# Warm-up work and kept blocks on TensorE, and 64 half-loaded rows sent to other partitions, in a two-layer feature kernel

**Profiler page.** The page is one execution under the profiler, slowest core; times in us unless marked ns, Lnnn a source line. Parts: engine busy times, 40 slices in busy tenths (PEclk is TensorE's granted clock), DMA queues, the critical chain, the costliest instruction groups (busy, mean ns, idle before and its releaser), DMA issues.

```text
span 109.7 us, 2657 instructions
## 1 busy us (share of the span) xinstructions
PE 52.9 (48%) x1236; PEld 44.6 (41%) x1236; DVE 91.7 (84%) x61; ACT 14.8 (13%) x20; POOL 8.1 (7%) x14
## 2 busy tenths in 40 slices
PE   0003920000039959000029995723989706998771
PEld 0004810000039958000029994702556305988550
DVE  0003599999999957989899999999999999999941
ACT  0404999900000000000000000010000000001000
POOL 8903000000000000000000000020000000001120
PEclk9999999999999999995555599679599985589999
DMA  3999999999999999999999999999999999999500
GB/s 71 388 432 466 418 426 455 418 440 448 388 455 426 431 440 396 446 418 411 422 422 418 417 429 420 426 417 429 412 412 411 412 406 405 397 396 387 166 4 1
DMA packets 6474, 42.20 MB, mean 385 GB/s; under 512 B 800, under 2 KB 2336, under 8 KB 4160
## 3 DMA queue, kind: packets, MB, share of 16 engines
q1 hardware_dynamic: 6368, 41.95, 92.4%
q10 hardware_dynamic: 96, 0.10, 0.3%
HBM read 42.04 MB, written 0.00 MB: 383 GB/s over the span
## 4 chain that ended last, share of the span: by engine, by line
DMA 53%; PE 25%; DVE 12%; SPq 4%; issue 3%; ACT 0%
DMA raw<-wfts 44%; PE acc L367 12%; PE acc L377 11%; DVE raw L304 9%; DMA raw<-bfts 9%; SPq L207 3%; DVE raw L313 3%; SPq L205 1%; PE p_x L403 0%; PE p_l1w L359 0%; PE p_x L410 0%; DVE mixed L327 0%; ACT b_sums L274 0%; PE p_y L417 0%; DVE y_out L335 0%
## 5 line engine op out<-in xcount | busy, mean ns | idle before, releaser
L313 DVE STREAM_TRANSPOSE raw<-raw 128x2560 f32<-128x2560 f32 x16 | 44.1, 2812 | 2.9 <-DMA raw<-wfts 2.9
L304 DVE STREAM_TRANSPOSE raw<-raw 128x2560 f32<-128x2560 f32 (+6 forms) x36 | 45.2, 1326 | 0.2 <-DMA raw<-bfts 0.2
L367 PE MATMUL acc<-raw,w_diag 128*32 128x128 f32 x640 | 23.9, 322 | 33.8 <-DVE raw L313 30.7
L367 PEld LDWEIGHTS acc<-raw,w_diag 128*32 128x32 f32 x640 | 22.4, 132 | 35.0 <-issue 21.2
L377 PE MATMUL acc<-raw,w_diag 128*32 128x128 f32 (+3 forms) x528 | 23.3, 339 | 10.0 <-DVE raw L304 8.9
L377 PEld LDWEIGHTS acc<-raw,w_diag 128*32 128x32 f32 x528 | 17.2, 127 | 15.8 <-DVE raw L304 10.5
L263 ACT COPY w_diag<-w_cols 32x640 f32<-32x640 f32 x8 | 10.4, 1349 | 0.2 <-DVE w_cols L288 0.2
L287 DVE COPY to_all<-small 32x128 f32<-32x128 f32 x1 | 0.2, 215 | 9.5 <-DMA small<-params 9.5
L272 ACT COPY w_sums<-acc 128x256 f32<-128x256 f32 x1 | 0.4, 372 | 49.9 <-PE acc L367 49.9
L342 PE MATMUL p_cols<-small,to_all 32*128 32x38 f32 x2 | 0.6, 402 | 9.9 <-DVE to_all L287 9.9
L236 POOL TENSOR_TENSOR mixed<-w_sums,mix 128x256 f32<-128x256 f32 x1 | 0.7, 724 | 62.0 <-ACT w_sums L272 62.0
(11 more groups left out here) (45 smaller groups left out, 14.4 us busy)
## 6 DMA issues: line engine op xcount, KB each, us to landing
raw<-wfts SPq DMA_DIRECT2D x7, 2560.0 KB, 30.7
raw<-bfts SPq DMA_DIRECT2D x9, 1280.0 KB, 21.1
raw<-bfts SPq DMA_DIRECT2D x6, 640.0 KB, 13.2
raw<-wfts SPq DMA_DIRECT2D x2, 1280.0 KB, 7.3
raw<-bfts SPq DMA_DIRECT2D x4, 480.0 KB, 16.7
raw<-bfts SPq DMA_DIRECT2D x4, 320.0 KB, 15.0
raw<-bfts SPq DMA_DIRECT2D x4, 240.0 KB, 12.2
raw<-bfts SPq DMA_DIRECT2D x4, 160.0 KB, 9.2
```

The lines of the kernel that those rows point to most:

```text
L304: return nc.vector.transpose(part, part)
L313: nc.vector.transpose(part, part).then_inc(rows_turned, 1)
L367: done = nc.tensor.matmul(acc[0][j * Q:(j + 1) * Q, group * HALF_T * Q:(group + 1) * HALF_T * Q], w_diag[:, b].rearrange("p q s o -> p (q ...
```

**Old kernel.**

- time, median of 3 (range): 111.09 us (110.99 to 111.12)
- time of the profiled execution, its span: 111.53 us, 109.7 us
- busy: VectorE, TensorE: 91.7 us (84%), 52.9 us (48%)
- data moved, mean rate: 42.20 MB, 385 GB/s
- granted TensorE clock, 93 to 96 us: 0.50
- granted TensorE clock, 99 to 106 us: 1.00
- VectorE's waits for loads of `wfts`: 2.9 us in 3 waits, the longest 1.82 us

**Task.**

```python
w = jnp.einsum('bf,of->bo', wfts, ft_w) + ft_b      # wfts: 1024 x 5120 f32, ft_w: 4 x 5120
b = jnp.einsum('bf,of->bo', bfts, ft_w) + ft_b      # bfts: 1024 x 5120 f32
acc = stm * jnp.concatenate([w, b], axis=1) + (1.0 - stm) * jnp.concatenate([b, w], axis=1)
l1_x = jnp.clip(acc, 0.0, 1.0)
l2_x = jnp.clip(jnp.einsum('bi,oi->bo', l1_x, l1_w) + l1_b, 0.0, 1.0)
return jnp.einsum('bi,oi->bo', l2_x, l2_w) + l2_b   # 1024 x 1
```

**Change tried.** In tile 0, the last 16 blocks (512 columns, 2 KB a row) are no longer loaded with the rest. The lower 64 rows of them come in eight loads of eight rows (every fourth partition), to their old place; the upper 64 rows come in eight such loads too, to partitions 0 to 63 of a new buffer `moved`. The old place of the upper rows is set to zero. Both parts are turned by themselves, and `moved` is multiplied with weights shifted by two groups.

The 24 blocks of six tiles that were multiplied ahead are no longer; a loop of 24 turns with two matmuls of 160 columns each runs in their place, its result unused. 32 blocks of the left halves wait for pieces of the tail (`KEPT`). In the small layers of the first 512 rows the four tiles stand side by side (one matmul each) instead of below each other (four each), and some of their matmuls come earlier.

```diff
+LOW, LOW_STEP = 8, 4
+LOW_BLOCKS = 16
+LOW_FIRST = BLOCKS - LOW_BLOCKS
+HALF_P = P // 2
+LOW_STARTS = [q * Q + r for q in range(HALF_P // Q) for r in range(LOW_STEP)]
+KEPT = ((1, 48, 8), (3, 56, 8), (4, 64, 8), (5, 72, 8))
-AHEAD_B, AHEAD_T = 24, 6
+WARM, WARM_T = 24, 5
...
+        low_part = slice(LOW_FIRST * Q, BLOCKS * Q)
...
-                part = slice(half * HALF_F, (half + 1) * HALF_F)
+                part = slice(half * HALF_F, HALF_F if half == 0 else LOW_FIRST * Q)
                 sp.dma_start(rows[0][:, 0, part], feats[0][:, 0, part]).then_inc(first_loaded[half], 16)
             for t in range(1, TILES):
                 sp.dma_start(rows[t // HALF_T][:, t % HALF_T], feats[0][:, t]).then_inc(row_loaded[t - 1], 16)
+                if t == 2:
+                    for p in LOW_STARTS:
+                        own = slice(p, p + (LOW - 1) * LOW_STEP + 1, LOW_STEP)
+                        sp.dma_start(rows[0][own, 0, low_part], feats[0][own, 0, low_part]).then_inc(low_loaded, 16)
+                if t == 3:
+                    for p in LOW_STARTS:
+                        own = slice(p, p + (LOW - 1) * LOW_STEP + 1, LOW_STEP)
+                        other = slice(HALF_P + p, HALF_P + p + (LOW - 1) * LOW_STEP + 1, LOW_STEP)
+                        sp.dma_start(moved[own], feats[0][other, 0, low_part]).then_inc(moved_loaded, 16)
...
+            nc.gpsimd.memset(rows[0][HALF_P:P, 0, low_part], 0.0).then_inc(upper_zeroed, 1)
...
+                if t == 2:
+                    dve.wait_ge(low_loaded, 16 * len(LOW_STARTS))
+                    part = rows[0][0:HALF_P, 0, low_part]
+                    nc.vector.transpose(part, part).then_inc(low_turned, 1)
+                if t == 3:
+                    dve.wait_ge(moved_loaded, 16 * len(LOW_STARTS))
+                    nc.vector.transpose(moved[:], moved[:]).then_inc(moved_turned, 1)
...
+            def multiply_moved():
+                weights = w_diag[0:HALF_P].rearrange("p b q s o -> p (b q s o)")
+                for b in range(LOW_FIRST, BLOCKS):
+                    j = b % NQ
+                    nc.tensor.matmul(acc[0][j * Q:(j + 1) * Q, 0:Q], weights[:, b * Q - Q // 2:b * Q + Q // 2],
+                                     moved[:, (b - LOW_FIRST) * Q:(b - LOW_FIRST + 1) * Q], start=False, stop=False)
...
+                if group == 0:
+                    pe.wait_ge(moved_turned, 1)
+                    multiply_moved()
...
-            pe.wait_ge(tiles_turned, AHEAD_T)
-            multiply(0, 0, AHEAD_B, 0, AHEAD_T)
+            pe.wait_ge(tiles_turned, WARM_T)
+            with pe.Fori(0, WARM):
+                for j in range(2):
+                    nc.tensor.matmul(p_y[1][j * Q:(j + 1) * Q, 0:WARM_T * Q],
+                                     w_diag[:, j].rearrange("p q s o -> p (q s o)"),
+                                     raw[0][:, 0:WARM_T, j * Q:(j + 1) * Q], start=True, stop=True)
             pe.wait_ge(tiles_turned, TILES)
-            multiply(0, AHEAD_B, HALF_B // 2 - AHEAD_B)
-            multiply(0, 0, AHEAD_B, AHEAD_T, TILES - AHEAD_T)
+            multiply(0, 0, HALF_B // 2)
             pe.wait_ge(tiles_turned, TILES + 1)
-            multiply(0, HALF_B // 2, HALF_B // 2).then_inc(unit_done, 1)
+            multiply(0, HALF_B // 2, KEPT[0][1] - HALF_B // 2)
+            for pieces, first, blocks in KEPT:
+                pe.wait_ge(tail_turned, pieces)
+                multiply(0, first, blocks)
+            pe.wait_ge(cols_ready, 1)
+            pe.wait_ge(w_mixed, 1)
+            add_groups(0)
+            pe.wait_ge(l1_ready, 1)
+            add_l1_bias_first()
```

More of the change, by code:

```diff
@@ L100, in evaluate @@
         raw = [sb(f"raw{s}", [P, TILES, HALF_F]) for s in range(SIDES)]
+        moved = sb("moved", [HALF_P, LOW_BLOCKS * Q])
         small = sb("small", [Q, S_END])
@@ L120, in evaluate @@
         b_sums = sb("b_sums", [P, N // 2])
[L121 to L126, removed]
+        x1_raw = sb("x1_raw", [Q, N // 2])
+        x2_raw = sb("x2_raw", [Q, N // 2])
+        y_raw = sb("y_raw", [NQ, N // 2])
+        x1 = [sb("x1_0", [Q, N // 2]), sb("x1_1", [P, GN])]
+        x2 = [sb("x2_0", [Q, N // 2]), sb("x2_1", [P, GN])]
+        y_out = [sb("y_out0", [NQ, N // 2]), sb("y_out1", [PAIRS, GN])]
         acc = [ps(f"acc{s}", [P, 512]) for s in range(SIDES)]
@@ L137, in evaluate @@
         first_loaded = [sem(f"first_loaded{half}") for half in range(2)]
+        low_loaded = sem("low_loaded")
+        moved_loaded = sem("moved_loaded")
+        upper_zeroed = sem("upper_zeroed")
+        low_turned = sem("low_turned")
+        moved_turned = sem("moved_turned")
         row_loaded = [sem(f"row_loaded{t}") for t in range(1, TILES)]
@@ L186, in evaluate @@
         halves = out.rearrange("(h b r) o -> h b (r o)", h=2, r=Q)
+        first_out = out.rearrange("(h t q r) o -> h q t (r o)", h=2, q=NQ, r=Q)[0]
         rows = [x[:].rearrange("p (t h) f -> p t (h f)", h=2) for x in raw]
         eye = small[:, S_EYE:S_EYE + Q]
+        low_part = slice(LOW_FIRST * Q, BLOCKS * Q)
         def repeat(part, times):
@@ L222, in _ @@
         def _(pool):
+            nc.gpsimd.memset(rows[0][HALF_P:P, 0, low_part], 0.0).then_inc(upper_zeroed, 1)
             nc.gpsimd.memset(one_row[:], 1.0).then_inc(row_set, 1)
             nc.gpsimd.memset(part_row[:], 1.0 / NQ).then_inc(row_set, 1)
+            pool.wait_ge(upper_zeroed, 1)
             nc.gpsimd.memset(w_diag[:], 0.0).then_inc(diag_zeroed, 1)
@@ L245, in _ @@
             pool.wait_ge(y_first_copied, 1)
-            nc.gpsimd.tensor_scalar(y_out[0][:], y_raw[:], cols[0:PAIRS, C_L2B:C_L2B + 1], None,
+            nc.gpsimd.tensor_scalar(y_out[0][:], y_raw[:], cols[0:NQ, C_L2B:C_L2B + 1], None,
                                     ALU.add).then_inc(y_first_ready, 1)
@@ L275, in _ @@
             act.wait_ge(x1_first_sum, 1)
-            nc.scalar.copy(x1_raw[:], p_x1[0][:, 0:GN]).then_inc(x1_first_copied, 1)
+            nc.scalar.copy(x1_raw[:], p_x1[0][0:Q, 0:N // 2]).then_inc(x1_first_copied, 1)
             act.wait_ge(x2_first_sum, 1)
-            nc.scalar.copy(x2_raw[:], p_x2[0][:, 0:GN]).then_inc(x2_first_copied, 1)
+            nc.scalar.copy(x2_raw[:], p_x2[0][0:Q, 0:N // 2]).then_inc(x2_first_copied, 1)
             act.wait_ge(y_first_sum, 1)
-            nc.scalar.copy(y_raw[:], p_y[0][0:PAIRS, 0:GN]).then_inc(y_first_copied, 1)
+            nc.scalar.copy(y_raw[:], p_y[0][0:NQ, 0:N // 2]).then_inc(y_first_copied, 1)
             act.wait_ge(y_first_ready, 1)
-            act.dma_start(halves[0], y_out[0][:]).then_inc(first_stored, 16)
+            act.dma_start(first_out, y_out[0][:].rearrange("q (t r) -> q t r", r=Q)).then_inc(first_stored, 16)
         @block.vector
@@ L311, in _ @@
                         dve.wait_ge(row_loaded[t - 1], 16)
-                    part = rows[t // HALF_T][:, t % HALF_T, half * HALF_F:(half + 1) * HALF_F]
+                    end = LOW_FIRST * Q if t == 0 and half == 1 else (half + 1) * HALF_F
+                    part = rows[t // HALF_T][:, t % HALF_T, half * HALF_F:end]
                     nc.vector.transpose(part, part).then_inc(rows_turned, 1)
+                if t == 2:
[5 more added lines that the diff above has]
+                    nc.vector.transpose(moved[:], moved[:]).then_inc(moved_turned, 1)
             for t in range(TILES):
@@ L356, in _, with add_l1_bias_first @@
                                  start=True, stop=False)
[L358 to L362, removed]
+            def add_l1_bias_first():
+                nc.tensor.matmul(p_x2[0][0:Q, 0:N // 2], l1b_all[:, 0:NQ].rearrange("k a m -> k (a m)"),
+                                 one_row[:, 0:N // 2], start=True, stop=False)
+            nc.tensor.matmul(p_x2[1][:, 0:GN], l1b_all[:].rearrange("k a m -> k (a m)"), one_row[:, 0:GN],
+                             start=True, stop=False)
             def multiply_rows(group, half):
@@ L382, in multiply, with add_groups_first, layer1_first, layer2_first @@
                 return done
+            def add_groups_first(side):
+                return nc.tensor.matmul(p_x1[0][0:Q, 0:N // 2], cols[:, C_SEL:C_SEL + Q], mixed[side][:, 0:N // 2],
+                                        start=side == 0, stop=side == 1)
+            def layer1_first():
+                return nc.tensor.matmul(p_x2[0][0:Q, 0:N // 2], l1_diag[0:Q, 0:NQ].rearrange("p q h -> p (q h)"),
+                                        x1[0][:], start=False, stop=True)
+            def layer2_first():
+                return nc.tensor.matmul(p_y[0][0:NQ, 0:N // 2], l2_diag[0:Q, 0:NQ], x2[0][:], start=True, stop=True)
+            def add_groups(side):
+                for g in range(GROUPS):
+                    t = HALF_T + g
+                    last = nc.tensor.matmul(p_x1[1][g * Q:(g + 1) * Q, 0:GN], cols[:, C_SEL:C_SEL + Q],
+                                            mixed[side][:, t * Q:(t + 1) * Q], start=side == 0, stop=side == 1)
+                return last
```

(32 more changed lines are left out.)

**Estimate beforehand.** It took VectorE's unbroken stretch from the last row tile, then TensorE's late tail, to bound the end. Earlier loads 0.4 us plus TensorE's tail 0.5 us: 111.1 less 0.9, about 110.2 us, range 109.5 to 111.1 us.

**Outcome.** The edit cost 1.1% of the run time.

The change makes the kernel slower: 112.46 us against 111.13 us (medians), ratio 1.0112, 95% interval [1.0099, 1.0125]. The median counts two disturbed executions that the ratio leaves out.

The account below looks back on a forecast made before the run.

Parts of the forecast that it names:

- from what I take to be the eight late engines and give them to the eight early ones: DMA transfers: moving 128 KB of rows, 16 KB each, between engine halves evens finishes some 1.7 us apart.
- Half of the lag has presumably grown by 54 us, so the last row tile lands 0.2 to 0.5 us earlier.: Last row tile, 54.01 us before: VectorE's unbroken stretch starts and ends 0.2 to 0.5 us earlier; with added turns, 0.4 us.
- The size of the burden: DMA engines: at 26 GB/s each, some 0.6 us less on one half, 0.6 us more on the other.
- The adverse case named in advance: Small loads exceed early engines' slack at 54 us, or slow loop turns delay TensorE: about 111.9 us; slower 0.13.
- Its other half: TensorE's warm-up loop: turns so slow that real work starts some 4 us late and never catches up; about 111.9 us.
- TensorE's backlog was to disappear: TensorE's tail: after the last turn only ten records remain, about 0.4 us instead of 0.95 us; 0.5 us gained.
- The clock: TensorE's first tail step: at full clock about 4.5 us instead of 7.06 us, mostly at a granted clock of 0.50.
- A later release of the first buffer: Rival: 32 added records in group 0 put TensorE's 3.59 us stall before the release, so loads start late; no chance given.

**Why the prediction was wrong.**

- **Forecast and outcome.** About 110.2 us was forecast, 0.9 us faster, with a 13% chance of slower; the kernel became 1.3 us slower (112.46 against 111.13 us).
- **The main cause.** Sixteen small loads of eight rows add about 1.05 us of delay to the eight DMA engines that carry them. TensorE's program is fetched in packets of 16 KB on the same engines, and two of these instruction fetches then fall on two of the eight and add some 1.5 us each. A load is complete when its last engine lands, so the first load of the tail (the right halves of `bfts`) is ready at 82.77 instead of 81.72 us, and the rest of the kernel follows it. The fourteen engines that were not hit twice had that load in place by 81.51 us: it takes both delays on one engine. The small loads with their two turns and the moved rows alone, with the old TensorE tail, took 112.28 us, ratio 1.0125; TensorE's half of the change alone 111.25 us, ratio 1.0013 [0.9993, 1.0034]. With three of four multiplications ahead of the tail left out, so that one fetch came before that load and missed the eight engines, the changed kernel had it at 81.45 us, and the kernel before, cut alike, at 81.25 us. The time of that cut form did not come back (113.03 us): a later fetch met one of the eight engines, and VectorE waited 1.16 us there. That two fetches met these engines in the changed kernel was read from its landings; no run placed a fetch by choice.
- **The step that failed** is that the moved rows take 16 KB each "from what I take to be the eight late engines and give them to the eight early ones". The trace did show half of the engines finishing 1.7 us late, but not which, and I took them for the eight that lose the rows. Before the change the 16 engines were level to 0.73 us when row tile 4 of `wfts` landed; the late ones arose one by one, each behind another instruction fetch. Two of the five fetches ahead of the tail went to engines that now carry the small loads, and an engine that is hit after it has been loaded cannot be evened by loading it.
- **"Half of the lag has presumably grown by 54 us, so the last row tile lands 0.2 to 0.5 us earlier."** It was ready 0.25 us earlier (53.76 against 54.01 us), but this was luck. The lag did not grow little by little: before the change two engines already had the whole 1.5 us by then, and after it the last engine was one that carries the small loads and had met no fetch yet. Both fetches on such engines, at 64.5 and 70.6 us, came behind it. The prediction treated VectorE's stretch from 54.01 us on as bound by its own work; it had almost no slack to the loads (a wait of 0.18 us at 81.74 us), and with them later it waited five times, 1.1 us in all.
- **The size of the burden.** 0.6 us less on one half and 0.6 us more on the other was expected, by bytes; at row tile 4 it was 0.7 us less and 1.05 us more. Some 0.4 us of the rise is not explained by bytes. The number of loads is not a likely source: two loads of 64 rows in place of the sixteen added 1.75 us (on all 16 engines), the sixteen 1.7 us (on eight). What both have in common is that they write to 64 partitions alone; no run separated that.
- **The adverse case named in advance** was that the sixteen small loads cost the early engines more than their slack at 54 us, with 111.9 us for it. It was near the cause but not it: at 54 us the loads were still early, and the loss came later, from the fetches, which the case did not have. Its other half, a loop that starts the real work too late, came about only in part: the multiplications ahead of the tail began at 82.76 instead of 75.99 us, but TensorE had caught up by the first tail step, which began right behind the turn that releases it (92.67 us).
- **TensorE's backlog was to disappear, for 0.5 us more.** The clock was right: the first tail step, forecast at 4.5 us, fell from 7.06 to 5.22 us with TensorE's half alone. The backlog at the end came from elsewhere. In that run TensorE stalled for 0.99 us up to 104.12 us, around a fetch at 101.7 us, and 30 matmuls still ran after 104.78 us; the last ended where it had. In the changed kernel itself VectorE's wait for the end of TensorE's tail fell only from 0.97 to 0.83 us. The prediction had seen that stall before the change (0.73 us near 102 us) and counted it as a part of the backlog that would go.
- **Rivals.** A later release of the first buffer (47.9 instead of 43.9 us) is not it: the loads behind it land without a gap, each 3.1 us after the one before from the first on, and with the release at 37.7 us, in the form with most multiplications left out, the changed kernel still took 113.03 us. The Trainium skill ("Runtime: NRT & Kernel Launch", Instruction fetch mechanics) says that programs are fetched in 16 KiB blocks of 256 instructions and that the cost of a block is mostly hidden; the block size agrees with the packets of the trace, the cost does not: stalls of 0.7 to 3.6 us on TensorE, and some 1.5 us on a data engine.

**What to carry to other kernels.**

Where transfers set the pace, look at the landing of each DMA engine and not at the mean busy share: the last engine sets every load. Before rows are shifted between engines, find out what made some of them late; a lag that grows in steps at the times of instruction fetches is no lasting property of a half. A stall for instructions late in the tail was not worked off here by a faster clock ahead of it (5.22 instead of 7.06 us for the first step, and the same end); whether it can be moved to a place with slack was not tried.

**What the runs showed that was not expected.**

- One instruction fetch of 16 KB, 1.1 us long, delays one data engine by some 1.5 us, and this lag stays to the end of a saturated stream. In the kernel before, with the fetches ahead of the tail cut to one, one engine landed the first load of the tail at 81.25 us and the other fifteen by 80.06 us. With five late engines that load was ready at 81.72 us: one late engine costs nearly as much as five, and the time stayed at 111.09 us.
- Thirty-two more matmul records, for the moved rows, moved a fetch of TensorE's program ahead of the release of a buffer: a stall of 3.59 us, and the release 4 us later. It cost nothing here: loads of `wfts` were under way until 53.7 us, and those behind the release followed without a gap.
- 128 KB into 64 partitions by one load took 0.65 us on all 16 engines, about 200 GB/s, half the rate of the stream.
